# Attention: query and key row blocks copied within SBUF from their parts, and the maxima's rows sent by SyncE

**Profiler page.** The page is one execution under the profiler, slowest core; times in us unless marked ns, Lnnn a source line. Parts: engine busy times, 40 slices in busy tenths (PEclk is TensorE's granted clock), DMA queues, the critical chain, the costliest instruction groups (busy, mean ns, idle before and its releaser), DMA issues.

```text
span 659.1 us, 13476 instructions
## 1 busy us (share of the span) xinstructions
PE 524.2 (80%) x4458; PEld 427.7 (65%) x4458; DVE 412.7 (63%) x746; ACT 311.4 (47%) x496; POOL 313.4 (48%) x431
## 2 busy tenths in 40 slices
PE   2957788688798888878887988687639788999996
PEld 2755677466576666666665656465428678888886
DVE  6584556556667776777677766755525645666554
ACT  1200232534545545544455554244356656778872
POOL 8200322635446454646454654441245545766661
PEclk9987999988989999999899988797858989999999
DMA  8300032333444435443444444433402433444421
GB/s 260 122 0 1 21 109 87 112 115 112 133 121 126 133 114 150 124 138 109 144 114 136 128 131 143 115 94 98 155 17 70 156 100 129 142 153 136 154 83 48
DMA packets 61507, 74.72 MB, mean 113 GB/s; under 512 B 8176, under 2 KB 50848, under 8 KB 61472
## 3 DMA queue, kind: packets, MB, share of 16 engines
q1 hardware_dynamic: 58576, 73.82, 35.8%
q10 hardware_dynamic: 2896, 0.46, 0.4%
HBM read 48.81 MB, written 16.78 MB: 100 GB/s over the span
## 4 chain that ended last, share of the span: by engine, by line
PE 33%; DMA 17%; ACT 13%; DVE 10%; issue 9%; POOL 6%; DVEq 4%; SPq 4%; ACTq 3%; POOLq 0%
DMA KP<-bounce 10%; DMA bounce<-QB 4%; SPq L581 4%; ACT PT L744 3%; DMA QP<-mB 3%; PE PM L1188 2%; ACT S L801 2%; PE PO L1215 2%; PE PO L1293 2%; DVEq L1023 2%; PE PM L1190 2%; PE PM L1189 2%; PE S L1188 2%; POOL QB L450 2%; PE S L1229 2%
## 5 line engine op out<-in xcount | busy, mean ns | idle before, releaser
L477 POOL TENSOR_SCALAR_AFFINE_SELECT PT<-PT 128x512 f32<-128x512 f32 x128 | 78.8, 640 | 111.2 <-ACT PT L744 111.2
L1052 DVE TENSOR_REDUCE mx<-S 128x4 f32<-128x1024 f32 x64 | 78.3, 1224 | 72.2 <-PE S L1259 72.2
L744 ACT ACTIVATE PT<-S 128x1536 f32<-128x1536 f32 x64 | 92.6, 1448 | 34.7 <-PE S L1274 15.0
L444 POOL TENSOR_TENSOR QR<-QF,QB 128x512 f32<-128x512 f32 x32 | 37.4, 1170 | 99.6 <-DVE QB L1000 99.6
L1293 PE MATMUL PO<-PT,Va 128*32 128x256 f32 (+1 forms) x1024 | 57.5, 344 | 11.5 <-POOL PT L477 11.1
L1270 PE MATMUL S<-QP,KP 98*128 98x256 bf16 x256 | 41.6, 288 | 29.2 <-DMA QP<-mB 18.5
L699 ACT ACTIVATE QF<-PM,bqk_sb 128x256 f32<-128x256 f32 x64 | 26.9, 471 | 77.6 <-PE PM L1190 77.4
L492 POOL TENSOR_TENSOR wL<-farena,wH 128x1024 fp32r<-128x1024 f32 x16 | 35.2, 2201 | 45.6 <-ACT wH L764 45.6
L1022 DVE RECIPROCAL SC<-SC 128x256 f32<-128x256 f32 x32 | 55.8, 1744 | 0.1
L1115 DVE TENSOR_TENSOR gL<-S,gH 128x512 fp32r<-128x512 f32 x32 | 22.0, 691 | 50.0 <-ACT gH L805 50.0
L722 ACT COPY OS<-PO 128x512 f32<-128x512 f32 x32 | 18.8, 586 | 71.8 <-PE PO L1293 71.8
(11 more groups left out here) (194 smaller groups left out, 1570.8 us busy)
## 6 DMA issues: line engine op xcount, KB each, us to landing
bounce<-QB SPq DMA_DIRECT2D x32, 384.0 KB, 3.2
farena<-in_wx SPq DMA_DIRECT2D x16, 515.0 KB, 3.7
farena<-in_wx SPq DMA_DIRECT2D x16, 512.0 KB, 3.7
QP<-bounce SPq DMA_DIRECT2D x32, 192.0 KB
KP<-bounce SPq DMA_DIRECT2D x32, 192.0 KB
hN<-in_x SPq DMA_DIRECT2D x8, 512.0 KB, 8.9
QP<-bounce SPq DMA_DIRECT2D x32, 128.0 KB
KP<-bounce SPq DMA_DIRECT2D x32, 128.0 KB
```

What stands on the lines that cost most here:

```text
L444: pool.tensor_tensor(QR[:, odd, :, :], QF[:, odd, :, :], QB[:, odd, :, 0, :], ALU.subtract).then_inc(s_r1, 1)
L477: pool.affine_select(out=v, in_=v, compare_op=ALU.is_ge, fill=0.0, base=0, pattern=[[0, GH], [1, P]], channel_multiplier=-1).then_inc(s_se ...
L744: nc.scalar.activation(PT[:, g, :], S2[:, :], ACT.Exp, scale=float(D) ** -0.5).then_inc(s_exp, 1)
L1052: dve.tensor_reduce(m[:, :, 1], S1[:, 0:1024].rearrange("p (h q) -> p h q", h=GH), AX, ALU.max).then_inc(s_mx, 1)
```

**Old kernel.**

| | before |
|---|---|
| time, median of 3 (lowest to highest) | 663.69 us (662.96 to 664.98) |
| profiled execution, its own time / its span | 660.84 us / 659.1 us |
| TensorE busy (matmul) | 524.2 us, 80% |
| VectorE / ScalarE / GpSimd busy | 412.7 / 311.4 / 313.4 us |
| in 90 to 470 us (attention): TensorE busy | 310.98 us of 380 us |
| granted TensorE clock in 190 to 290 / 290 to 390 / 390 to 470 us | 1.00 / 0.97 / 0.85 |
| DMA engines' busy share in 290 to 390 us | 0.43 |
| landing of bounce<-QB, 384 KB, from its issue | 3.2 us |
| landing of QP<-mB, 4 KB, from its issue | 2.8 us |

**Computes.**

```python
h = x @ W1 + b1                                  # x: (16, 256, 256), after a layer norm
h = jnp.swapaxes(h.reshape(B, S, H, 3 * d), 1, 2)
q, k, v = (h[..., :d], h[..., d:2 * d], h[..., 2 * d:])
w = jnp.einsum('bhqd,bhkd->bhqk', q, k) / dk
mask = jnp.tril(jnp.ones((S, S), dtype=x.dtype))
w = jax.nn.softmax(w * mask - (1.0 - mask) * NEG_BIG, axis=-1)
a = jnp.einsum('bhqk,bhkd->bhqd', w, v)
a = jnp.swapaxes(a, 1, 2).reshape(B, S, E)
return a @ Wp + bp
```

**Change tried.** The DRAM buffer is gone. QP and KP become views of one tile QK, in which the query and key rows of a head lie side by side, and six DMAs for each unit copy each block of 16 rows (a query part and a key part) straight from QB: one when the high parts are made, three behind the middle parts, two behind the low parts. A block is copied from 128 partitions, two rows of 512 B each, into 16 partitions. The engines that write a half of QB again wait until the blocks of the unit before in that half have landed. The maxima are kept by key tile and then head, transposed by two TensorE instructions into eight rows of 256 columns, and sent by SyncE, not ScalarE. In even slots VectorE makes them right behind the reciprocal's drain, ahead of the low part of xT and the multiply; in odd slots they stay behind the multiply. The float32 weights w1 are staged in PT instead of QP.

```diff
--- before.py
+++ after.py
@@ -53,7 +53,6 @@
 
 def tower(nc, x, wd, bd, w1, bqk, bv, wp, bp, wp1, bp1, wp2, bp2, wx, wo, bo, out):
 
-    bounce = nc.dram_tensor("bounce", [RING, 2, 3, P, S], BF16).ap()
     with ExitStack() as ctx:
         def sb(name, shape, dt=F32):
             return ctx.enter_context(nc.sbuf_tensor(name, shape, dt))
@@ -84,7 +83,7 @@
         idx8 = sb("idx8", [B // 2, 2, 8], U32)
         idxr = sb("idxr", [1, B], U32)
 
-        mB = sb("mB", [TT * HU, 2, 2, P], BF16)
+        mB = sb("mB", [HU, 2, 2, S], BF16)
 
 
         early = ExitStack()
@@ -92,8 +91,8 @@
         def sb(name, shape, dt=F32):
             return early.enter_context(nc.sbuf_tensor(name, shape, dt))
 
-        QP = sb("QP", [P, RING, HU, S], BF16)
-        KP = sb("KP", [P, RING, HU, S], BF16)
+        QK = sb("QK", [P, RING, HU, 2, S], BF16)
+        QP, KP = QK[:, :, :, 0, :], QK[:, :, :, 1, :]
         arena = sb("arena", [P, ARENA])
         cur = [0]
 
@@ -105,8 +104,6 @@
         w1H = sb("w1H", [P, CH, 3, E], F32R)
         w1L = sb("w1L", [P, CH, 3, E], F32R)
 
-        w1_sb = QP[:, :, :, :].rearrange("p r h t -> p (r h t)")[:, 0:2 * CH * 3 * E].bitcast(F32).rearrange(
-            "p (c o e) -> p c o e", c=CH, o=3)
         wp_sb = sb("wp_sb", [P, UPI, E])
         bqk_sb = sb("bqk_sb", [P, UPI, 2])
         bv_sb = sb("bv_sb", [P, E])
@@ -114,6 +111,7 @@
         QF = sb("QF", [P, 2, 2, S])
         QR = sb("QR", [P, 2, 2, S])
         QB = sb("QB", [P, 2, 2, 3, S], BF16)
+        PARTS = QB[:, :, :, :, :].rearrange("p b o s t -> p b (o s) t")
         Va = sb("Va", [P, 2, TT, H, D, 2])
         PT = sb("PT", [P, 2, 1536])
         OS = sb("OS", [P, 2, 2, S])
@@ -142,6 +140,7 @@
         assert cur[0] <= ARENA
 
         Y1S = [OS[:, b, 0, :] for b in range(2)]
+        w1_sb = PT[:, 1, :].rearrange("p (c o e) -> p c o e", c=CH, o=3)
         PROD = PT[:, 0, :].rearrange("p (n m b s) -> p n m b s", n=B, m=4, b=8)
         qf, qr = flat4(QF), flat4(QR)
         ONES, DIAG, RED, QS = qf[:, 0:128], qf[:, 128:256], qf[:, 256:272], qf[:, 272:432]
@@ -240,7 +239,6 @@
         s_r1 = sem("s_r1")
         s_mid = sem("s_mid")
         s_lo = sem("s_lo")
-        s_scr = sem("s_scr")
         s_qp = [sem(f"s_qp{r}") for r in range(RING)]
         s_p1 = sem("s_p1")
         s_mx = sem("s_mx")
@@ -388,6 +386,11 @@
         def unit_ok(u):
             return not isinstance(u, int) or 0 <= u < UNITS
 
+        def parts_sent(eng, u, k, lap):
+
+            if unit_ok(u + 2):
+                need(eng, s_qp[(k + 2) % RING], (lap + (k + 2) // RING + 1) * 96)
+
         def image_ok(n):
             return not isinstance(n, int) or 0 <= n < B
 
@@ -557,7 +560,6 @@
             sp.dma_start(bp_sb[:, :], bcast(bp, [P, E])).then_inc(s_wts, 16)
 
             def slot(u, n, k, lap):
-                v, w = u + 1, u + 3
                 if unit_ok(u - 1):
 
                     b = (k - 1) % 2
@@ -565,27 +567,26 @@
                     need_sp(s_ac, u - 2)
                     for c, dst in ((0, AU), (1, SC)):
                         sp.dma_start(dst[:, b, :], OS[c:P:2, b, :, :]).then_inc(s_oc[b], 16)
-                if unit_ok(w):
-
-
-                    r = (k + 3) % RING
-                    need_sp(s_scr, (w + 1) * 16)
-                    need_sp(s_p2, (w - 3) * 2)
-                    for o, dst, plan in ((0, QP, ((0, 0, 3, 3), (3, 0, 2, 2), (5, 0, 1, 1))),
-                                         (1, KP, ((0, 0, 1, 3), (3, 1, 1, 2), (5, 2, 1, 1)))):
-                        for at, part0, parts, count in plan:
-                            src = bounce[r, o, part0:part0 + parts].rearrange("s (d h) t -> (s d) (h t)", h=HU)
-                            if parts < count:
-                                src = bounce[r, o, part0:part0 + 1].rearrange(
-                                    "s (d h) t -> s d (h t)", h=HU).to_broadcast([count, D, HU * S])
-                            sp.dma_start(dst[at * D:(at + count) * D, r, :, :], src).then_inc(s_qp[r], 16)
+                if unit_ok(u + 1):
+
+                    need_sp(s_ms, u + 2)
+                    for s in range(2):
+                        sp.dma_start(QP[KQ + s:KQ + s + 1, (k + 1) % RING, :, :],
+                                     mB[:, (k + 1) % 2, s, :]).then_inc(s_mrow, 16)
                 w = u + 4
                 if unit_ok(w):
 
-                    need_sp(s_lo, w + 1)
-                    need_sp(s_qp[k % RING], (lap + (k + 4) // RING) * 96)
-                    sp.dma_start(bounce[k % RING].rearrange("o s p t -> p (o s) t"),
-                                 QB[:, k % 2, :, :, :].rearrange("p o s t -> p (o s) t")).then_inc(s_scr, 16)
+                    send(u, k, s_hi, (w - 3) * 2, ((0, 0, 0),))
+                    send(u, k, s_mid, 0, ((1, 1, 0), (2, 0, 1), (3, 1, 1)))
+                    send(u, k, s_lo, 0, ((4, 2, 0), (5, 0, 2)))
+
+            def send(u, k, made, scored, blocks):
+
+                need_sp(made, u + 5)
+                need_sp(s_p2, scored)
+                for at, q, kk in blocks:
+                    sp.dma_start(QK[at * D:(at + 1) * D, k % RING, :, :, :],
+                                 PARTS[:, k % 2, q:4 + kk:3 + kk - q, :]).then_inc(s_qp[k % RING], 16)
 
             prologue(sp, nothing, slot)
             def router(part_, step):
@@ -698,18 +699,12 @@
                     for o in range(2):
                         nc.scalar.activation(QF[:, odd, o, :], PM[:, o * S:(o + 1) * S], ACT.Identity,
                                              bias=bqk_sb[:, odd, o:o + 1]).then_inc(s_qa, 1)
-                if unit_ok(u + 1):
-
-                    need_act(s_ms, u + 2)
-                    for s in range(2):
-                        act.dma_start(QP[KQ + s:KQ + s + 1, (k + 1) % RING, :, :].rearrange(
-                            "p h (t q) -> p (h t) q", t=TT), mB[:, (k + 1) % 2, s, :]).then_inc(s_mrow, 16)
                 if unit_ok(u):
                     exponential(u, 1)
                 if unit_ok(w):
 
                     need(act, s_r1, w + 1)
-                    need(act, s_scr, (w - 1) * 16)
+                    parts_sent(act, u, k, lap)
                     nc.scalar.copy(QB[:, odd, :, 1, :], QR[:, odd, :, :]).then_inc(s_mid, 1)
                 if isinstance(u, int) and u == UNITS - 1:
 
@@ -982,21 +977,14 @@
                     normalise(u, n, k)
                 elif not odd and image_ok(n + 2):
                     low_part(u, n, k)
-                if unit_ok(u + 1):
-
-                    b = (k + 1) % 2
-                    need(dve, s_mt, u + 2)
-                    need(dve, s_mrow, u * 32)
-                    dve.tensor_scalar(mB[:, b, 0, :], S1[0:TT * HU, 1024:1024 + P], -1.0, None, ALU.mult)
-                    dve.drain()
-                    dve.scalar_tensor_tensor(out=mB[:, b, 1, :], in0=S1[0:TT * HU, 1024:1024 + P], scalar=-1.0,
-                                             in1=mB[:, b, 0, :], op0=ALU.mult, op1=ALU.subtract).then_inc(s_ms, 1)
+                if unit_ok(u + 1) and (not unit_ok(u - 2) or odd):
+                    max_rows(u, k)
                 if unit_ok(v):
                     row_max(v, k + 2, 0)
                 if unit_ok(w):
 
                     need(dve, s_qa, (w + 1) * 2)
-                    need(dve, s_scr, (w - 1) * 16)
+                    parts_sent(dve, u, k, lap)
                     dve.tensor_copy(QB[:, odd, :, 0, :], QF[:, odd, :, :]).then_inc(s_hi, 1)
                 if not odd and image_ok(n + 3):
 
@@ -1016,11 +1004,23 @@
                 if odd and image_ok(n - 1):
                     join(n - 1)
 
+            def max_rows(u, k):
+
+                b = (k + 1) % 2
+                need(dve, s_mt, u + 2)
+                need(dve, s_mrow, u * 32)
+                dve.tensor_scalar(mB[:, b, 0, :], S1[0:HU, 1024:1024 + S], -1.0, None, ALU.mult)
+                dve.drain()
+                dve.scalar_tensor_tensor(out=mB[:, b, 1, :], in0=S1[0:HU, 1024:1024 + S], scalar=-1.0,
+                                         in1=mB[:, b, 0, :], op0=ALU.mult, op1=ALU.subtract).then_inc(s_ms, 1)
+
             def normalise(u, n, k):
 
                 need(dve, s_oc[k % 2], n * 32)
                 dve.reciprocal(SC[:, k % 2, :], SC[:, k % 2, :])
                 dve.drain()
+                if k % 2 == 0 and unit_ok(u + 1):
+                    max_rows(u, k)
                 if k % 2 == 0 and image_ok(n + 2):
                     low_part(u, n, k)
 
@@ -1048,10 +1048,10 @@
                 b = kv % 2
                 need(dve, s_p1, v * 2 + (g + 1))
                 need(dve, s_mt, v - 1)
-                m = mx[:, b, :].rearrange("p (h t) -> p h t", t=TT)[:, GH * g:GH * (g + 1), :]
-                dve.tensor_reduce(m[:, :, 1],
+                m = mx[:, b, :].rearrange("p (t h) -> p t h", t=TT)[:, :, GH * g:GH * (g + 1)]
+                dve.tensor_reduce(m[:, 1, :],
```

(7 more changed lines are left out.)

**Predicted.** Attention was taken as 32 slots of about 12.3 us, with TensorE idle 52.3 us on KP, maxima rows and mB. Six tenths of 18.6 + 18.5 + 7.6 = 44.7 us, about 27 us, gave 663.7 - 27 = 637 us, range 618 to 656.

**After the run.** Run time went down by 4.5%.

| | before | after |
|---|---|---|
| time, median (lowest to highest) | 663.33 us (659.76 to 664.98) | 631.76 us (630.3 to 637.83) |
| ratio to before, 95% interval | | 0.9545 (0.9496 to 0.9593) |
| profiled execution, its time / its span | 660.84 / 659.1 us | 630.78 / 629.0 us |
| DMA packets of SyncE's queue, share of 16 engines | 58576, 35.8% | 74288, 45.1% |
| first to last start of scores_exp's first matmul (L1270) | 117.5 to 493.6 us | 117.6 to 463.1 us |

The gain lies in the attention: 376.1 us have become 345.5 us there, and the stretches ahead of it and behind it last as long as before.

The account below looks back on a forecast made before the run.

Parts of the forecast that it names:

- The round trip through DRAM is worth the 18.6 us that TensorE waits for KP: Attention, KP blocks back from DRAM: without the round trip nearly all of TensorE's 18.6 us idle there should go.
- DMA KP<-bounce 10%: Profile chain's load of KP, 10% of 659.1 us; with the store's 4%, 92 us, of which only 18.6 us was priced.
- Sending the rows when they are made takes most of the 18.5 us that TensorE waits for them: Two rows of maxima in QP: sent when made, not after ScalarE's QF, taking most of TensorE's 18.5 us wait.
- It also frees ScalarE, and from its exponential hang the select and the second weighted sum: ScalarE: its second row took 0.92 us to issue and the exponential behind began 0.98 us late; no gain given.
- In even slots about half of the 15.2 us that TensorE waits for the maxima goes: VectorE's mB, even slots: maxima no longer wait for the low part and its multiply, saving about half of 15.2 us.
- the 7.6 us of the term: Gain counted in the sum for the maxima made earlier in even slots, about half of the 15.2 us wait.
- six tenths of the waits: Share of the 44.7 us of expected TensorE wait savings that was counted on, about 27 us.
- The strongest way to end slower, packets of twice their price: SyncE's queue: packets into few partitions take twice 64 ns, about 13.7 us a slot, total about 705 us; slower 0.09.

**Why the prediction came out right, though not by its terms.**

The prediction was a gain of 27 us, from 663.7 to 637 us, with 618 to 656 us as the range; 631.8 us was measured, 31.6 us less than before. Direction, size and the places of two of the gains were right. The causes that it named for them were only partly so.

**The main cause.** The largest part of the gain, 14.6 us of 30.6 us, is that two slow loads of KP are gone, and not that the way through DRAM is. Three things make up the gain, shown one on top of the other by the ratio to the kernel before. Cutting the two KP loads that repeat a part over three and two blocks into loads of 16 rows, with nothing else changed and the DRAM buffer kept, gave 0.9778. Letting SyncE send the rows of maxima as well gave 0.9712. The whole change without its early maxima in even slots gave 0.9814, and with them 0.9545. In the profiled stretch of attention (the first to the last start of scores_exp's first matmul) these four and the kernel before took 361.5, 352.2, 356.8, 345.5 and 376.1 us. So the slow loads are worth 14.6 us of the 30.6 us; ScalarE's release is worth 7 to 9 us (9.3 us with the DRAM buffer; 7.4 us with the direct fills, where the stretch took 352.9 us with ScalarE sending), the order in even slots 11.3 us. Taking DRAM out of the way, together with the new layout of the maxima, gave nothing that these runs show (4.6 us longer). The 14.6 us are not the two waits that went with the slow loads, 18.6 us for KP and 16.3 of the 18.5 us for the rows of maxima: TensorE's idle time fell by 2.9 us only, from 79.3 to 76.4 us, as the wait for mB grew from 15.2 to 41.1 us and that for the select from 11.1 to 15.4 us. The other 11.7 us are busy time, 285.1 us instead of 296.8 us for the same matmuls, at a granted clock of 0.95 instead of 0.91. By the ratios the even order is worth more, 0.9814 - 0.9545 or some 18 us, and ScalarE's release some 4 to 10 us.

**"The round trip through DRAM is worth the 18.6 us that TensorE waits for KP": the wait went, the reason was wrong.** With the round trip kept and the repeated loads cut, TensorE's wait for KP fell from 18.6 us to nothing; the loads that had landed 6.45 to 8.09 us after the last one's issue landed after 2.1 to 3.4 us. The chain's row "DMA KP<-bounce 10%" had been read as the price of a path; it was the price of two badly shaped transfers on it. The Trainium skill (DMA: Bandwidth & Descriptors, section Rules for kernel authors) says that a leading broadcast of c copies confines a DMA to at most c engines. The traces agree: the two repeated loads together reported their landing in 7 steps where loads of 16 rows made 16 each, and the last eight steps of a unit came 4.4 us (median) behind the others. On how many engines each of the two ran is not told by the steps alone.

**"Sending the rows when they are made takes most of the 18.5 us that TensorE waits for them": the sum was right by two errors.** With the direct fills and ScalarE still sending, that wait was 2.3 us; with the DRAM buffer, KP in blocks and ScalarE sending it was 2.2 us. The rows were late because their 4 KB landed up to 6.8 us after the issue in the kernel with the repeated KP loads, and at most 3.8 us with these cut. The Trainium skill (DMA: Bandwidth & Descriptors, section Issuing engines are not separate DMA queues) says that DMAs issued by different engines run on the same 16 DMA engines and interleave, and the trace agrees: the rows sent by ScalarE were held up by loads sent by SyncE. So this wait and the one for KP were one cause, counted as two terms.

**"It also frees ScalarE, and from its exponential hang the select and the second weighted sum": right, and it was the real price of the sending.** With ScalarE sending, the weighted sums waited 16.7 us for the select; with SyncE sending, 3.3 us. The prediction named this and gave it no us.

**"In even slots about half of the 15.2 us that TensorE waits for the maxima goes": this term failed.** The wait rose to 38.4 us. The new order does work: with it undone the wait is 51.6 us and the stretch 11.3 us longer, more than the 7.6 us of the term; what failed is the row that the term was taken from, since it did not stay as it was. Once nothing earlier in the slot holds TensorE, it reaches the maxima sooner and VectorE is next: in odd slots the reciprocal and the multiply still stand ahead of them (1.58 us of idle a slot, 0.44 us in even slots). A wait that was hidden behind another one is not in its own row. It is not free to take either: with the maxima at the head of every slot the kernel took 668.0 us, because VectorE then waited 37.6 us for the transposes and the low part came late, and the granted clock fell to 0.91.

**What the sum left out.** Idle time in the stretch fell by 19.7 us only. The other 10.9 us came from the clock: 2883 matmuls took 296.8 us at a granted mean of 0.91, and 2915 took 285.9 us at 0.95. Before, a slot in which TensorE was busy 1.44 of 3.60 us was followed by 4.2 us at a mean grant of 0.60, part of it at 1.2 GHz, though not every pause has such a fall behind it. The sum of the idle time does not settle it: with the slow loads cut it was nearly as long as before and the clock was 0.95 already, while the order in even slots took 13.4 us of idle time away (73.1 to 59.6 us) and left the clock at 0.95 and the busy time 2.1 us longer. So the clock's part came mainly with the slow loads; how they lowered it is not shown. Taking six tenths of the waits as the gain covered this, and the growth of the waits for mB and the select, by luck and not by a term.

**The strongest way to end slower, packets of twice their price, did not come.** The mean packet of SyncE's queue took 61 ns after, 64 ns before, and the DMA engines were busy 0.56 of the stretch. But 64 ns was the mean of a mix with packets of 4 KB and no price for 512 B: by the packet records those took 26.8 ns before and 45.1 ns after, 1.7 times as long. A unit's blocks are not 1536 packets of 512 B either: one block's two rows adjoin in QB and go as 128 packets of 1 KB, beside 1280 of 512 B. At 45.1 and 102.3 ns (the means of both sizes in the stretch) that is about 4.4 us a slot, an estimate, where the prediction had 6.1 us.

**What stays open.** Whether direct fills cost a little against quick loads from DRAM, or are equal: the kernel with the DRAM buffer has its maxima in 16 rows of 128, where VectorE's two instructions take 0.27 us each instead of 0.41 us, and that was not tried apart. The shares of the three parts hold in this order of adding them; the sending alone, added to the slow loads, made the kernel slower (681.7 us), since the KP loads then stood behind the maxima in SyncE's list and TensorE waited 63.3 us for them.

**What to carry to other kernels.**

When a transfer stands high on the chain of waits, look at the shape of each load and at its landing time before pricing the path that it runs on: one edit of the load's pattern, with the DRAM buffer kept, gave 2.2% here. Waits that share a DMA's time are one cause, and a wait of a busy engine hides the next one; predict the wait that comes next by asking when the engine would arrive there, and look at busy time and granted clock beside the idle time: here two waits went, the idle time hardly fell, and the gain came through the clock. A small send belongs on an engine whose next instruction nobody waits for, and ahead of nothing in that engine's list that is itself late.

**What the runs showed of the hardware.**

Two loads of KP that read one source three times and twice landed, with the third, 6.45 to 8.09 us after the last issue (median 7.0 us), while six loads of 16 rows with the same bytes landed after 2.4 us (2.1 to 3.4 us). The two repeated loads reported 7 steps to their semaphore, where two loads of 16 rows report 32. In the kernel with the repeated loads, 4 KB sent from another engine took up to 6.8 us instead of at most 3.8 us with these cut. Packets of 512 B on SyncE's queue took 45.1 ns on average when blocks were copied from 128 partitions of SBUF into 16, and 26.8 ns in the kernel before, where they were mainly the stores to DRAM; 128 KB landed in 3.9 us (2.9 to 5.3 us). TensorE's granted clock in attention was 0.91 with 79.3 us of idle time before, and 0.95 with 76.4 us once the slow loads were cut.
